# Norms three sequences ahead and unread products in a feature pipeline; relative attention's loads and norms moved into the expert steps before it

### Which function is being tuned?

```
x = x + cosine_attention(layernorm(x));    x = x + top2_experts(layernorm(x))        # L0
x = x + feature_attention(layernorm(x));   x = x + top1_experts(layernorm(x))        # L1
x = x + selective_scan(layernorm(x));      x = x + expert_choice(layernorm(x))       # L2
x = x + relative_attention(layernorm(x));  x = x + threshold_experts(layernorm(x))   # L3

# feature_attention: q, k -> exp(t @ proj - 0.5 |t|^2 - max) + eps, then k'^T v and q' (k'^T v) by head
# expert_choice: per sequence each of 8 experts takes its 128 best tokens;
#   y = gelu(x[idx] @ w1) @ w2 * p, added back at idx
# relative_attention: 16 heads of 64; scores = q k^T / 4 + rel_bias[bucket(k - q)], softmax, @ v, @ Wo
```

### Which lines change?

In feature attention GpSimd normalises three sequences ahead instead of two, with one more buffer, and takes the mean as a negated scalar, so that its product is (add, multiply) instead of (subtract, multiply); the negation is one more small VectorE operation for each sequence. TensorE gets 512-column products that nobody reads: two at the start of that stage, five in its last two turns, and fourteen in the lists of the top-2 experts. The weights and biases of relative attention are loaded behind the routing of the expert-choice layer, and its norms, transposes and copies are made inside the 64 steps of that layer (two tiles turned at a time, in steps 16, 17, 24, 25, ...), with sequences 6 and 7 turned at the end. The stage of loads and norms in front of relative attention is gone.

```diff
                 pe.matmul(chip.psum[2][:, 0:NT * E8], chip.ones[:], flat(taken), start=True, stop=True).then_inc(counted, 1)
+                if top > 1:
+                    for _ in range(6):
+                        pe.matmul(chip.psum[4][:], chip.ident[:], chip.x[:, 0:TPS, :].rearrange("p t d -> p (t d)"), start=True, stop=True)
                 for n in range(NK):
                     if n % CHUNK == 0:
+                        if top > 1:
+                            pe.matmul(chip.psum[4][:], chip.ident[:], chip.x[:, 0:TPS, :].rearrange("p t d -> p (t d)"), start=True, stop=True)
                         pe.wait_ge(at_row_ready, n // CHUNK + 1)
...
+            sem(n) for n in ("mv_ready", "xn_ready", "xn_turned", "xnT_ready", "dve_order", "pool_order"))
+        NORM_AT, TURN_AT = 3 * E8 - 5, 2 * E8
...
-        zeroed = sem("zeroed")
+        zeroed, half_ready = sem("zeroed"), sem("half_ready")
+        halves = sorted(turned_at)
...
+                c = Chain(pool, pool_order)
+                def normalise(q):
+                    cut = slice(q * TPS, (q + 1) * TPS)
+                    pool.wait_ge(mv_ready, q + 1)
+                    if q >= 2:
+                        pool.wait_ge(x_turned, TURN_AT + (q - 2) * E8 + 2)
+                    chip.apart(pool)
+                    c.link(pool.tensor_scalar(var[:, cut], mv[:, cut, 1], LN_EPS, 0.0, ALU.add, ALU.add))
+                    c.link(pool.tensor_tensor(rstd[:, cut], var[:, cut], minus_half[:].to_broadcast([P, TPS]), ALU.pow))
+                    chip.apart(pool)
+                    for t in range(TPS):
+                        n = q * TPS + t
+                        ins = pool.tensor_scalar(xn[q % 2][:, t, :], chip.x[:, n, :], minus_mean[:, n:n + 1], rstd[:, n:n + 1], ALU.add, ALU.mult)
+                    ins.then_inc(xn_ready, 1)
                 for m in range(M):
+                    if m >= NORM_AT and (m - NORM_AT) % E8 == 0:
+                        normalise((m - NORM_AT) // E8)
                     if m >= NX:
                         pool.wait_ge(x_turned, m - NX + 1)
...
                     pool.indirect_dma_start(xs[m % NX][:], None, xn_rows, bass.IndirectOffsetOnAxis(ap=source[:, m:m + 1], axis=0),
...
             def _(act):
+                def take_normed(q):
+                    act.wait_ge(xn_turned, turned_last.index(q) + 1)
+                    act.copy(ahead.xnT_all[:, q * S:(q + 1) * S], x_bank[q % 2][:]).then_inc(xnT_ready, 1)
                 def take_answer(m):
...
                     dve.tensor_copy(xT[m % 2][:], x_bank[m % 2][:, 0:P]).then_inc(xT_ready, 1)
+                    if m in turned_at:
+                        q, c2 = turned_at[m]
+                        half = ahead.xnT_all[:, q * S + c2 * HALF * P:q * S + (c2 + 1) * HALF * P]
...
+                c = Chain(dve, dve_order)
+                def statistics(q):
+                    dve.wait_ge(added, q + 1)
+                    for n in range(q * TPS, (q + 1) * TPS):
+                        ins = dve.bn_stats(stats[:, n, :], chip.x[:, n, :])
+                    c.link(ins)
+                    for n in range(q * TPS, (q + 1) * TPS):
+                        ins = dve.bn_aggr(mv[:, n, :], stats[:, n, :])
+                    c.link(ins)
+                    cut = slice(q * TPS, (q + 1) * TPS)
+                    dve.tensor_scalar(minus_mean[:, cut], mv[:, cut, 0], -1.0, None, ALU.mult).then_inc(mv_ready, 1)
...
                         add((m - 4) // E8)
+                    if m >= 5 and (m - 5) % E8 == E8 - 1:
+                        statistics((m - 5) // E8)
                 add(B - 1)
+                statistics(B - 1)
...
                         pe.wait_ge(xT_ready, m - 1)
-                    pe.transpose(x_bank[m % 2][:, 0:P], xs[m % NX][:], chip.ident[:]).then_inc(x_turned, 1)
+                    if m - 2 in turned_at:
+                        pe.wait_ge(half_ready, halves.index(m - 2) + 1)
+                    ins = pe.transpose(x_bank[m % 2][:, 0:P], xs[m % NX][:], chip.ident[:])
+                    if m in turned_at:
+                        q, c2 = turned_at[m]
+                        pe.wait_ge(xn_ready, q + 1)
+                        for t in range(HALF):
+                            ins = pe.transpose(x_bank[m % 2][:, (t + 1) * P:(t + 2) * P], xn[q % 2][:, c2 * HALF + t, :], chip.ident[:])
+                    ins.then_inc(x_turned, 1)
+                def turn_last(q):
+                    pe.wait_ge(xn_ready, q + 1)
+                    for t in range(TPS):
+                        ins = pe.transpose(x_bank[q % 2][:, t * P:(t + 1) * P], xn[q % 2][:, t, :], chip.ident[:])
+                    ins.then_inc(xn_turned, 1)
                 def hidden(m):
...
                 second(M - 1)
+                pe.wait_ge(xT_ready, M)
+                turn_last(turned_last[0])
                 scatter(M - 2)
                 scatter(M - 1)
-def expert_choice_experts(chip, w):
+                turn_last(turned_last[1])
+def expert_choice_experts(chip, w, ahead):
     L = "l2f"
...
-        lists = route(chip, ctx, L, E8, None, capacity=P)
-        chosen_tokens_experts(chip, L, xn_rows, lists, w1, w2, loaded, ACT.Gelu)
+        relative_loaded = chip.sem(f"{L}_relative_loaded")
+        lists = route(chip, ctx, L, E8, None, capacity=P, load_behind=lambda sp: ahead.load(chip, sp, relative_loaded))
+        chosen_tokens_experts(chip, L, xn_rows, lists, w1, w2, loaded, ACT.Gelu, ahead, relative_loaded)
...
-def relative_position_attention(chip, w):
+class RelativeAhead:
+    GW = S + (TPS - 1) * P
+    def __init__(self, chip, ctx, w):
+        sb = lambda name, shape: chip.sb(ctx, f"relative_{name}", shape)
+        self.w = w
+        self.w_qk, self.w_v, self.w_o = sb("w_qk", [P, 2, H3 * DK3]), sb("w_v", [P, H3 * DK3]), sb("w_o", [P, H3 // 2, D])
+        self.bias, self.xnT_all = sb("bias", [P, H3, self.GW]), sb("xnT_all", [P, NT * P])
+    def load(self, chip, sp, loaded):
+        w = self.w
+        sp.dma_start(self.w_qk[:, 0, :], w["Wq"]).then_inc(loaded, 16)
+        sp.dma_start(self.w_qk[:, 1, :], w["Wk"]).then_inc(loaded, 16)
+        sp.dma_start(self.w_v[:], w["Wv"]).then_inc(loaded, 16)
+        sp.dma_start(self.w_o[:], w["Wo"].rearrange("(g p) d -> p g d", p=P)).then_inc(loaded, 16)
+        sp.wait_ge(chip.biases_placed, 16 * H3)
+        for h in range(H3):
+            band = bass.AP(chip.by_place.tensor, h * (P * (SPAN + 1)) + (P - 1), [[SPAN, P], [1, self.GW]])
+            sp.dma_start(self.bias[:, h, :], band).then_inc(loaded, 16)
+    def wait(self, sp, loaded):
+        sp.wait_ge(loaded, 16 * (4 + H3))
...
+def relative_position_attention(chip, ahead):
...
-        bias = sb("bias", [P, H3, GW])
+        w_qk, w_v, w_o, bias, xnT_all = ahead.w_qk, ahead.w_v, ahead.w_o, ahead.bias, ahead.xnT_all
         xT, oT, yT = sb("xT", [P, S]), sb("oT", [P, S]), sb("yT", [P, S])
...
         den, rden = sb("den", [P, TPS, 2]), sb("rden", [P, TPS, 2])
-        weights = sem("weights_loaded")
-        bias_loaded = [sem(f"bias_loaded{hp}") for hp in range(HP)]
-        with nc.Block() as block:
-            @block.sync
...
-                sp.dma_start(w_v[:], w["Wv"]).then_inc(weights, 16)
...
-        xnT_all = normalise_all(chip, ctx, "l3a")
...
     HALF = TPS // 2
     KEYS, QUERIES = 0, 1
+    AHEAD = 3
...
+        xn, xnT = [sb(f"xn{u}", [P, TPS, D]) for u in range(AHEAD)], two("xnT", [P, S])
         kq, squares = (two(n, [P, 2, S]) for n in ("kq", "squares"))
...
                         ins = dve.bn_aggr(mv[:, n, :], stats[:, n, :])
-                    ins.then_inc(mv_ready, 1)
+                    c.link(ins)
+                    cut = slice(q * TPS, (q + 1) * TPS)
+                    dve.tensor_scalar(minus_mean[:, cut], mv[:, cut, 0], -1.0, None, ALU.mult).then_inc(mv_ready, 1)
                 def largest(q, n, c2):
...
                         n = q * TPS + t
-                        ins = pool.tensor_scalar(xn[q % 2][:, t, :], chip.x[:, n, :], mv[:, n, 0:1], rstd[:, n:n + 1], ALU.subtract, ALU.mult)
+                        ins = pool.tensor_scalar(xn[q % AHEAD][:, t, :], chip.x[:, n, :], minus_mean[:, n:n + 1], rstd[:, n:n + 1], ALU.add, ALU.mult)
...
                 for n in (KEYS, QUERIES):
                     square(0, n)
+                normalise(2)
                 for i in range(B):
...
-                    if i + 2 < B:
-                        normalise(i + 2)
+                    if i + AHEAD < B:
+                        normalise(i + AHEAD)
...
+                def keep_running(n, bank):
+                    for _ in range(n):
+                        pe.matmul(chip.psum[bank][:], chip.ident[:], held.packed[:, 0:S], start=True, stop=True)
                 bk.open(pe)
+                keep_running(1, 2)
                 pe.wait_ge(held.prepared, 1)
                 fold()
                 fold_bias()
+                keep_running(1, 2)
                 turn(0)
                 project(0, KEYS)
...
```

(92 more changed lines are left out.)

### What does the profiler show before the change?

The page is one execution under the profiler, slowest core; times in us unless marked ns, Lnnn a source line. Parts: engine busy times, 40 slices in busy tenths (PEclk is TensorE's granted clock), DMA queues, the critical chain, the costliest instruction groups (busy, mean ns, idle before and its releaser), DMA issues. The chain is left out here.

```text
span 3247.5 us, 45058 instructions
## 1 busy us (share of the span) xinstructions
PE 2851.5 (88%) x14331; PEld 1790.2 (55%) x14358; DVE 1642.2 (51%) x3968; ACT 1508.1 (46%) x3014; POOL 1403.3 (43%) x1281
## 2 busy tenths in 40 slices
PE   6886995986759989757979999999999998999998
PEld 4566995775623333337963444444444444677776
DVE  4445444553139999974234555555555555211111
ACT  3431332321348777622325665666665664344443
POOL 0012774523739999933324555555555554000000
PEclk9896997876969999988988999999999999899999
DMA  5002664002622222220030000000000000000000
GB/s 167 0 26 75 207 201 123 1 15 81 168 72 74 80 76 76 78 85 24 25 123 1 1 0 0 0 0 0 0 1 0 0 1 1 13 13 6 13 6 26
DMA packets 96120, 151.21 MB, mean 47 GB/s; under 512 B 13203, under 2 KB 48934, under 8 KB 95958
## 3 DMA queue, kind: packets, MB, share of 16 engines
q1 hardware_dynamic: 85334, 127.88, 12.6%
q0 software_dynamic: 10240, 20.99, 2.9%
q10 hardware_dynamic: 384, 0.46, 0.1%
HBM read 132.18 MB, written 25.50 MB: 49 GB/s over the span
## 5 line engine op out<-in xcount | busy, mean ns | idle before, releaser
L1456 POOL TENSOR_TENSOR l3a_p<-l3a_p,l3a_rden 128x512 f32<-128x512 f32 x512 | 521.5, 1040 | 487.0 <-DVE l3a_rden L1495 484.3
L1485 DVE CUSTOM_DVE_ANT_0 l3a_p<-bank,l3a_bias 128x512 f32<-128x512 f32 x512 | 333.4, 689 | 199.4 <-PE bank L1634 192.5
L1555 ACT ACTIVATE l3a_p<-l3a_p,l3a_low 128x512 f32<-128x512 f32 x512 | 365.4, 718 | 7.5 <-DVE l3a_low L1485 7.5
L1643 PEld LDWEIGHTS bank<-ident,l3a_p 128*128 128x128 f32 x2048 | 228.3, 140 | 167.2 <-issue 158.0
L2351 POOL TENSOR_TENSOR l2a_dBu<-l2a_du,l2a_bs 128x1024 f32<-128x1024 f32 x128 | 299.2, 2351 | 33.7 <-DVE l2a_h L2575 32.6
L1561 ACT COPY l3a_pT<-bank 128x512 f32<-128x512 f32 x256 | 150.4, 587 | 324.7 <-PE bank L1643 324.4
L2575 DVE TENSOR_TENSOR_SCAN l2a_h<-bank,l2a_dBu 128x1024 f32<-128x1024 f32 x128 | 290.4, 2280 | 8.7 <-ACT bank L2482 8.7
L1634 PE MATMUL bank<-l3a_kT,l3a_qT 64*128 64x512 f32 x1024 | 291.4, 645 | 1.0 <-ACT l3a_kT L1546 0.7
L1643 PE MATMUL bank<-ident,l3a_p 128*128 128x128 f32 x2048 | 274.9, 277 | 3.8 <-DVE l3a_pT L1491 3.2
L860 DVE SCALAR_TENSOR_TENSOR x<-bank,l3f_gates,x 128x128 f32 x256 | 85.5, 351 | 370.8 <-PE bank L888 370.8
L888 PEld LDWEIGHTS bank<-l3fe_w,l3fe_h 128*128 128x128 f32 x2048 | 233.7, 192 | 15.3 <-issue 15.3
(11 more groups left out here) (490 smaller groups left out, 4781.7 us busy)
## 6 DMA issues: line engine op xcount, KB each, us to landing
l2a_bs<-l2a_b_rows SPq DMA_DIRECT2D x128, 256.0 KB, 3.1
l0fe_wi<-in_L_ffn_in_dram SPq DMA_DIRECT2D x40, 516.0 KB, 4.8
l0fe_wo<-in_L_ffn_out_dram SPq DMA_DIRECT2D x40, 320.0 KB, 3.3
by_place<-by_distance SPq DMA_DIRECT2D x16, 512.0 KB, 14.3
l1fe_wo<-in_L_ffn_out_dram SPq DMA_DIRECT2D x24, 320.0 KB, 3.4
l3a_bias<-by_place SPq DMA_DIRECT2D x16, 448.0 KB, 13.1
l1fe_wi<-in_L_ffn_in_dram SPq DMA_DIRECT2D x24, 258.0 KB, 3.7
l0fe_answers<-l0f_y_rows SPq DMA_DIRECT2D x16, 256.0 KB, 4.9
```

What stands on the lines that cost most here:

```text
L1456: ins = pool.tensor_tensor(a, a, rden[:, t, h:h + 1].to_broadcast([P, S]), ALU.mult)
L1485: bk.drain(dve.tensor_tensor_reduce(p[u % 2][h][:, t, :], ps(job)[:], bias[:, u % HP * 2 + h, b0:b0 + S], 1.0, 3.0e38, ALU.add, ALU.min, l ...
L1555: ins = act.activation(a, a, ACT.Exp, bias=low[h][:, t:t + 1], scale=-1.0, accum_out=den[:, t, h:h + 1])
L1643: ins = pe.transpose(ps(job)[:, t * P:(t + 1) * P], p[u % 2][h][:, t, kt * P:(kt + 1) * P], chip.ident[:])
```

### How fast was the old version?

| what | value |
|---|---|
| median of three runs | 3238.1 us |
| the profiled execution's own time, and its span | 3249.25 us, 3247.5 us |
| feature attention in the trace | 549.1 to 715.0 us |
| expert-choice steps: one step | 2.79 us (start of one turn at 1654.61 to the next at 1657.39) |
| relative attention: loads issued | 1667.34 to 1680.45 us, then norms from 1680.89 |
| relative attention: first projection | 1703.50 us |
| normalising product of the feature stage (subtract, multiply), 128 x 128 | 794 ns |
| normalising product of the other norm stages (multiply, add), 128 x 128 | 448 ns |

### What did the forecast say?

Three changed places, each with its own limit, nearly all gain from the boundary: -22 there net of the steps, -8 and -5 in feature attention, -1 in the lists, sum -36 us, so 3202 us, range 3190 to 3218.

### Did it help?

New time over old: 0.9844, so faster.

The kernel after takes 3188.61 us (median of 4, 3182.22 to 3195.8), the kernel before beside it 3238.51 us (3233.96 to 3245.65): a ratio of 0.9844, with a 95% interval of 0.9825 to 0.9862, or 49.9 us less. The profiled execution took 3195.8 us, with a span of 3194.0 us (3247.5 before), so the two traces differ by 53.5 us.

| stretch | before | after | difference |
|---|---|---|---|
| top-2 lists: counting to the copy of the lists | 40.41 | 35.02 | -5.4 |
| top-2 experts, to the start of feature attention | 257.07 | 254.91 | -2.2 |
| feature attention to its last turn's squares | 134.36 | 122.05 | -12.3 |
| its tail, to the last affine step | 30.13 | 25.50 | -4.6 |
| the norms, routing and experts behind it (code unchanged) | 208.14 | 204.58 | -3.6 |

The account below looks back on a forecast made before the run.

Parts of the forecast that it names:

- VectorE sets the pace: Top-2 lists: VectorE and TensorE both full, VectorE setting the pace, so a faster clock shortens only the last chunk: -1 us.
- The relative attention loop itself is untouched: Loop of relative attention: the change leaves it as it was, with no gain or loss put down for it.
- the boundary: Between expert choice and relative attention: 37.1 us falls to 8 to 9, taking away 28.5; net -22 after the steps' payback.
- the stalls in the steps: Expert-choice steps: GpSimd's norm lands hardly before TensorE turns it; 3 us allowed, beside about 3 for 24 more transposes.
- the start of feature attention: Feature attention: TensorE's 5.3 us wait for the third norm goes, 2 of slow products, first norm 1.3 shorter: -8 us.
- 2 to leave the stage: Boundary before relative attention: 2 us for leaving the stage, one part of the 8 to 9 us left there.
- The way to the slower side: Expert-choice steps: eight GpSimd norms ahead of fetches cost TensorE 3 to 4 us each, clock not lifted: about 3245 us; slower 0.02.
- The loads behind routing: Expert-choice layer: loads for relative attention move behind routing, where VectorE works alone, and should cost nothing.
- The tail: Feature attention's last turns: high clock would take about 10 us off; unread products cost 2 to 4, may not hold it: -5.

### Why was the prediction right in direction and short by 13 us?

The main cause of the measured 49.9 us is that the stage of loads and norms in front of relative attention is gone: with that part alone undone and all else kept, the kernel took 3215.55 us against 3188.61, so it is worth 26.9 us. The second cause is the clock: with the unread products left out the kernel took 3206.23 us, so they are worth 14 to 18 us, of which 5.4 in the lists are shown beyond scatter, and some 4 at the start of feature attention in one trace. The rest lies in the norms of feature attention (with the third sequence ahead taken back, that stretch took 6.5 us longer).

The forecast was 36 us less, 3202 us with a range of 3190 to 3218; it was 3188.61. Two of its steps failed in their mechanism. "VectorE sets the pace" in the lists was wrong: TensorE at the low clock did, and they gained 5.4 us instead of 1. "The relative attention loop itself is untouched" put at nothing a stretch that gained 4.7 us. Three more terms were mis-sized, the boundary, the stalls in the steps and the start of feature attention. One by one:

- **The boundary was to fall from 37.1 us to 8 or 9 (-28.5).** It fell from 37.06 to 12.77 us, -24.3. The mechanism held: the statistics, norm, transposes and copy of the last sequence took 6.84 us, where 6.2 was foreseen. The term that was mis-sized is "2 to leave the stage": it took 5.9 us. GpSimd has the last norm, and its drain at the block's end ran for 6.98 us, until 1656.1, while all others had ended by 1652.6. With that norm on VectorE and ScalarE the drain was as long (6.99 us) but ran early; leaving took 2.4 us and the boundary 7.54. The profile of before showed this drain too, at 6.51 us, but hidden 18.7 us ahead of the release. The Trainium skill, "Perfetto Trace Analysis", section "Sequencer-only Instruction (DRAIN, etc)", says that the window shown for such an instruction starts once its semaphore wait is over. By that, the 7 us are the drain's own and not a wait for another engine; the trace agrees, since it is 6.51, 6.98 and 6.99 us with the other engines in three different states.

- **The steps were to pay back 3 us for 24 more transposes and 3 us for stalls behind GpSimd's norms.** The steps went from 186.91 to 189.90 us, +3.0 (+3.7 in four other traces). The two steps of a sequence that turn its rows took 3.12 and 3.01 us instead of 2.79, 0.55 us in all and six times over, which is the size expected of the transposes. TensorE waited 0.2 us for a norm in all 64 steps, so the stalls never came. It was close: GpSimd finished each of these norms 0.05 us before TensorE turned its rows. The way to the slower side, 3 to 4 us for each of eight norms, failed here.

- **The loads behind routing were to cost nothing.** This held. From the start of the expert-choice layer to its first fetch, the stretch that they moved into, it is 65.5 us before and after.

- **"The relative attention loop itself is untouched."** This failed. It gained 4.7 us: six turns took 125.80 us each before and 125.05 after. The change takes a wait and a marker out of the body of VectorE's loop, for each of eight pairs of heads. With both put back on a semaphore that was long reached, a turn took 125.72 us, VectorE's wait at the jump back returned (14.2 us in six; 14.7 before, none after), and the packets of instructions rose from 65 to 96 (95 before). So the length of the loop's body costs here, not what it waited for. That the wait is one for instructions is read from those packets; no run isolates it further.

- **The head of feature attention was to gain 8 us from one wait of 5.3 us, slow products behind it and a first norm shorter by 1.3 us.** It gained 12.3, of which 11.8 lie before the first turn's sixteen products. The mechanism was right and its size too small. Two waits went there and not one, 5.3 us for the third sequence and 2.9 for the first, and the products came 3.6 us sooner on top of that, where 2 was foreseen. The four later waits, 0.77 us each, went as well, but the turns they stood in gained only 0.5 us. Three sequences ahead give 6.5 us of it; the norms at 452 ns a product instead of 793, and the unread products (3.8 us in one trace), give the rest.

- **The tail was to gain 5 us from a high clock in the last turns.** It gained 4.6, but this agreement is partly luck. Only the last sixteen products ran fast (1.90 us); those of the turn before still took 3.65, at a granted clock of 0.50. With the same code the tail took 21.5 us in another trace, at 1.00 throughout, and 28.4 in a third. Without the unread products it took 26.95 us, which lies between these, so what they do for the tail is not shown.

- **The lists were to gain 1 us, "since VectorE sets the pace".** They gained 5.4. Both engines showed 10.00 us busy in 10, and I took the wrong one for the slower. TensorE took 3.4 us for each of eight chunks and VectorE 2.64, so TensorE ended 6.8 us after VectorE and the low clock set the end; at the high clock a chunk took TensorE 1.91 us, and it ended 1.4 us after. Six unread products ahead of the lists and one before each of eight chunks held 1.00 where the real work alone stayed at 0.50.

- **Nothing was foreseen for the stage behind feature attention.** Its code is unchanged, and it gained 3.6 us (207.29 us with the unread products left out, against 204.58 and 208.14 before). Its first stretch of norms ran at 1.00 instead of 0.73, but that gave only 0.5 us; in a kernel whose norms there ran at 0.79 the stage still took 204.83 us. Most of the rest arose some 75 us into it, where the clock rose one block of the experts earlier; why is open.

Summed: 4.4 us more in the lists, 4.3 in the head of feature attention, 3.6 behind it, 4.7 in the loop and 3.0 for stalls that never came, 4.2 less at the boundary: 15.8 us beyond the forecast -36, so about -52. The profiled pair shows -53.5 and the medians -49.9; the 3.6 us between these two pairs is scatter of single executions.

### What carries over to other kernels?

Where two engines are both full, compare the time that each takes for one chunk, and look at which one the other waits for at the very end: that one is the slower. Where a producer is late, look at each wait's place: the waits at the start of the pipeline paid here, the short ones in its turns did not. When a stage's last work moves to GpSimd, its drain moves with it: look for that drain in the profile of before, hidden behind the other engines, and add it to the new end. Products that nobody reads paid in the lists, where TensorE ran at 0.50 and set the pace; elsewhere, compare several traces of the same code first.

### What did the runs show of the hardware that I had not expected?

- GpSimd's drain at the end of the expert-choice block takes 6.5 to 7.0 us, whether its last work is a fetch (6.51) or a norm (6.98 and 6.99, with 1.7 us of products still running at its start).
- VectorE loses 2.4 us at six of the seven jumps back of a loop whose body is longer by one wait and one marker for each of eight pairs of heads, and nothing without them; 0.67 us of it a turn reach the end of the turn.
- TensorE busy for 10.00 us in 10 with real products stays at 0.50 in the lists; 14 unread 512-column products bring it to 1.00, and the records of the products go from 421 to 275 ns. What about them lifts the clock (their number, their width or where they stand) was not taken apart.
- With the same code the granted clock in the tail of feature attention differs from one execution to the next: it fell to 0.50 in three of four traces and stayed at 1.00 in the fourth, and the tail took 21.5 to 28.4 us.
